# Twenty-two identity products on TensorE in the first iteration of a decoder-layer kernel

## The diff under test

TensorE's program gets a helper that multiplies the identity (128x128, float32) by itself into a bank of PSUM that nobody reads at that time, with no semaphore of its own. It is called four times, all in the first of the 16 iterations: 11 products ahead of the wait for `wosum`, 5 between `next_u(0)` and the product `p1T` by `u1`, 2 ahead of the wait for tile 0's sum, and 4 behind the product of `ctxK`.

```diff
+            def spare_products(count):
+
+                for _ in range(count):
+                    pe.matmul(SB[3][:, 0:P], ident[:], ident[:], start=True, stop=True)
+
             def fold():
 
+                spare_products(11)
                 pe.wait_ge(S["fold_step"], 2)
                 pe.wait_ge(S["wosum_step"], 7)
                 for h in range(C2):
@@ in step
                     if first(a):
                         pe.wait_ge(S["fold_step"], 4)
                         next_u(0)
+                        spare_products(5)
                     pe.wait_ge(S["p1T_ev"], a + 1)
                     pe.wait_ge(S["u_ev"], a + 1)
                     if live(1):
@@ in step
                     if live(2):
                         pe.wait_ge(S["av_done"], c + 1)
                     values(b)
+                if first(a):
+                    spare_products(2)
                 if live(0):
                     pe.wait_ge(S["ctxK_in"], 16 * (a + 1))
                     pe.wait_ge(S["x1_done"], a + 1)
                     if first(a):
                         pe.wait_ge(S["w2_in"], 48)
                     pe.matmul(B7[:, 0:D], ctxK[:], heads_last(xwk_s[:]), start=True, stop=True).then_inc(S["kp_done"], 1)
+                if first(a):
+                    spare_products(4)
                 if live(1):
                     pe.wait_ge(S["max_done"], 2 * b + 2)
                     turned_scores_of().then_inc(S["turned_done"], 1)
```

## The program it belongs to

```
x = x + attn(layernorm(x))               # 16 query heads, one shared K/V head of 128; queries are not used:
                                         #   softmax(v_lin @ k_lin.T / 128) @ v_lin, same for every head, @ Wo
x = x + xattn(layernorm(x), ctx, pos)    # 32 heads of 8, axial rotary positions, @ Wout
x = x + ffn(layernorm(x))                # 16 experts, top 4 of 2 of 4 groups, plus a shared SwiGLU of 352
```

## Where the time went without the edit

| | before |
|---|---|
| median of 3 runs | 558.13 us (557.91 to 558.71) |
| profiled execution, its own time | 558.34 us |
| its span in the trace | 556.4 us |
| TensorE (PE) busy | 485.7 us, 87% |
| VectorE (DVE) busy | 338.5 us, 61% |
| ScalarE (ACT) busy | 268.2 us, 48% |
| PE's share of the chain that ended last | 75% |
| mean granted TensorE clock | 0.965 |

### Its profile

One profiled execution on the slowest core, in us unless ns is written; L12 is line 12 of the kernel. 1 busy time (PEld: TensorE's weight loads), 2 busy tenths in 40 slices (PEclk: granted clock), 3 DMA queues, 4 the chain that ended last, 5 costly groups with the idle time before them and its releaser, 6 DMA issues.

```text
span 556.4 us, 15282 instructions
## 1 busy us (share of the span) xinstructions
PE 485.7 (87%) x4995; PEld 377.1 (68%) x4996; DVE 338.5 (61%) x1262; ACT 268.2 (48%) x763; POOL 225.5 (41%) x220
## 2 busy tenths in 40 slices
PE   3577799999999999999988769999999999999920
PEld 2354578878778788787867657767777777777710
DVE  3568798888888889888897823323333333333325
ACT  4245656677666686666845213334343433343400
POOL 1111023343234432334314604566665656565630
PEclk9999899999999999999997899999999999999975
DMA  6820223123231232322361234888766666666579
GB/s 214 233 96 2 70 70 109 62 91 100 89 98 64 89 110 80 99 74 78 110 206 56 92 101 70 153 157 148 116 111 104 110 105 107 108 109 108 82 158 333
DMA packets 56779, 62.22 MB, mean 112 GB/s; under 512 B 7664, under 2 KB 51088, under 8 KB 56720
## 3 DMA queue, kind: packets, MB, share of 16 engines
q1 hardware_dynamic: 39984, 39.95, 24.6%
q0 software_dynamic: 14448, 19.31, 20.9%
q10 hardware_dynamic: 2288, 2.18, 1.2%
HBM read 33.18 MB, written 28.23 MB: 110 GB/s over the span
## 4 chain that ended last, share of the span: by engine, by line
PE 75%; DVE 10%; ACT 6%; DMA 4%; issue 2%; SPq 1%; ACTq 0%; DVEq 0%; POOLq 0%
PE scores L1768 17%; PE scores L1777 12%; PE scores L1462 7%; PE bank L1375 6%; PE scores L1400 4%; PE bank L1385 3%; PE bank L1484 3%; PE scores L1784 3%; PE scores L1424 3%; PE bank L1496 3%; PE bank L1451 3%; PE bank L1432 3%; ACT probT L590 2%; PE bank L1512 2%; DMA prob<-in_wo 2%
## 5 line engine op out<-in xcount | busy, mean ns | idle before, releaser
L1768 PE MATMUL scores<-up_s,xn1T 128*128 x316 | 106.6, 460 | 0.7 <-ACT xn1T L746 0.7
L1777 PE MATMUL scores<-down_s,xn2T 88*128 x316 | 82.5, 383 | 0.6 <-ACT xn2T L754 0.6
L510 POOL DMA_INDIRECT acc<-yspace,xspace x40 | 62.1, 1552 | 51.3 <-DVE yspace L1342 37.1
L1337 DVE TENSOR_TENSOR xn<-xn,scores 128x176 f32<-128x176 f32 x79 | 26.7, 338 | 91.3 <-ACT xn L750 91.3
L510 POOL DMA_INDIRECT acc<-yspace,probT x39 | 60.5, 1551 | 40.0 <-DVE yspace L1342 21.8
L1768 PEld LDWEIGHTS scores<-up_s,xn1T 128*128 128x128 f32 x316 | 53.7, 190 | 17.6 <-issue 0.9
L470 POOL DMA_INDIRECT routed<-xrow,sloti x44 | 44.0, 1001 | 44.3 <-DVE sloti L957 34.2
L1777 PEld LDWEIGHTS scores<-down_s,xn2T 88*128 88x128 f32 x316 | 53.7, 190 | 6.6 <-issue 1.0
L754 ACT ACTIVATE xn2T<-scores 88x256 f32<-88x256 f32 x79 | 30.0, 380 | 57.3 <-PE scores L1784 57.3
L750 ACT ACTIVATE xn<-scores 128x176 f32<-128x176 f32 x79 | 25.1, 317 | 64.6 <-PE scores L1768 64.6
L489 POOL TENSOR_TENSOR kr<-kr,ks 128x256 f32<-128x256 f32 x16 | 11.6, 725 | 97.4 <-DVE ks L1237 97.4
(11 more groups left out here) (228 smaller groups left out, 995.1 us busy)
## 6 DMA issues: line engine op xcount, KB each, us to landing
up_s<-in_upw SPq DMA_DIRECT2D x16, 352.0 KB
xspace<-routed SPq DMA_DIRECT2D x40, 136.5 KB, 2.5
probT<-routed SPq DMA_DIRECT2D x39, 136.5 KB, 2.5
acc<-zeros SPq DMA_DIRECT2D x34, 128.0 KB, 3.0
down_s<-in_downw SPq DMA_DIRECT2D x16, 176.0 KB
routed<-pad SPq DMA_DIRECT2D x17, 136.5 KB, 3.1
xn3T_all<-acc SPq DMA_DIRECT2D x4, 512.0 KB, 6.2
out<-xres SPq DMA_DIRECT2D x4, 512.0 KB, 4.2
```

The source lines that it names most:

```text
L510: pool.indirect_dma_start(acc[k % 2], bass.IndirectOffsetOnAxis(ap=xg[k][:, D:D + 1].bitcast(I32), axis=0), y[k], None, compute_op=ALU.add ...
L1768: last = pe.matmul(SB[0][:, 0:2 * INTER], xgT[:, h * P:h * P + P], up_s[:, bass.ds(e, 1), h, :].rearrange("p a n -> p (a n)"), start=h == ...
L1777: last = pe.matmul(SB[1 + 2 * (k % 2)][:, 0:D], aT[:, h, :], down_s[:, bass.ds(e, 1), h, :].rearrange("p a n -> p (a n)"), start=h == 0, s ...
```

## Timing with the edit

Faster: a run takes 0.62% less time than it did.

| | before | with the 22 products |
|---|---|---|
| median | 558.13 us (5 runs, 556.45 to 558.98) | 554.51 us (5 runs, 552.93 to 554.88) |
| ratio, 95% interval | | 0.9938 (0.9912 to 0.9964) |
| median on another chip, ratio | 557.56 us (23 runs) | 555.90 us (12 runs): 0.9960 (0.9932 to 0.9989) |
| profiled execution, its span | 558.34 us, 556.4 us | 554.56 us, 552.7 us |
| PE busy | 485.7 us | 487.0 us |

The kernel became faster by 3.6 us, on the other chip, where the comparison was repeated with more executions, by 0.40% (2.2 us).

A forecast was written before the change was run, and what follows sets the result against it. TensorE's wait for the sum over heads, then small products at the low clock, were taken to set the end; -0.2 + 0.9 + 0.8 - 0.6 - 0.1 + 1.7 = 2.5 us saved gave 555.6 us, range 553.9 to 558.3.

The forecast's parts named there:

- The eleven products would delay the fold by 0.2 us: Ahead of the fold: eleven products in a 4.62 us gap take 5.1 us if all slow, so it starts 0.2 us later.
- The fold and the product behind it save 0.9 + 0.8 us, the five products give back 0.6: With the clock high from the fold on, it and the following product save 0.9 + 0.8 us; the five products cost 0.6.
- The last six products were to cost 0.1 us: The last six products lie in waits for the layer norm and cost about 0.1 us.
- The other eleven products hold the clock up and save 1.7 us in the next projections: If the clock is held up, the next projections' 3.67 us on the chain fall to about 2.0, saving 1.7 us.
- The gate weights cost at most a fraction of a microsecond: The next transposes need the gate weights, landed at 28.3 us; at most a fraction of a microsecond is lost.
- The shift lasts to the end: The loop behind is paced by compute, so the 2.5 us gained should last to the end.

## Looking back

### Why the kernel became faster, and how far the prediction holds

The forecast was 555.6 us (553.9 to 558.3), with 0.74 on faster; the kernel went from 558.13 to 554.51 us, ratio 0.9938 (0.9912 to 0.9964), and on a second chip to 0.9960 (0.9932 to 0.9989).

**Main cause.** The eleven products ahead of the fold of `wosum` put TensorE at 2.4 GHz before the fold starts. The fold's four instructions of 256 columns take 1.10 us instead of 2.04, the product with `wu_s` 1.13 instead of 1.84, and both lay on the chain that ended last in the trace of before. In all six traces with these eleven products the fold took 1.10 us, in all four without them 2.04. With the eleven alone, the product of `p1T` by `u1` starts 3.49 us behind the fold's start in both traces, against 5.31 and 5.38 us in two traces of before: 1.8 us.

For the whole kernel, in one set of runs on one chip the eleven alone ran at a ratio of 0.9962 (0.9931 to 0.9992) and all 22 beside them at 0.9960; in a separate set of runs the eleven alone had 0.9975 (0.9942 to 1.0009), and all but the five behind `next_u(0)` had 0.9954 (0.9928 to 0.9980). At an equal granted clock over the whole execution, the eleven alone and all 22 are an estimated 1.6 and 1.5 us faster than before in the first of these sets (standard error 0.4), which is the size of what they save at the start.

That this comes of the work in the products, and not of instructions being issued there, is shown by 22 products of 8 columns in the same places: 4.70 us of PE busy ahead of the fold, the fold still in 2.04 us, and the kernel at 1.0039 (1.0004 to 1.0074) of before.

**The eleven products would delay the fold by 0.2 us: they cost nothing.** I had them take up to 5.1 us. They took 3.62 us, since the clock rose on the way (22 instructions that stayed slow, those of 8 columns, took 4.70), and were done 0.91 us before `wosum`. In the five other traces with them they took 3.33 to 4.15 us and were done 0.33 to 1.53 us before it.

**The fold and the product behind it save 0.9 + 0.8 us, the five products give back 0.6: right within half a microsecond.** The two items shortened by 0.94 and 0.71 us. The five delay `p1T` by `u1` by 0.38 us (3.87 with them, 3.48 or 3.49 without). Net 1.44 us sooner than in the first trace of before, where I had 1.0 (my own terms add up to 0.9). The last six products were to cost 0.1 us; they cost nothing that the traces show.

**The other eleven products hold the clock up and save 1.7 us in the next projections: this step fails.** In the first pair of traces it looked true: 12.39 us from the fold's start to the scores of tile 1 before, 9.25 after. But the projections were just as fast with the eleven ahead of the fold alone (8.94 us), and in a second trace of the unchanged kernel (10.83 us). There the low time came a few microseconds later instead, at 33 to 37 us (granted 0.57); with all 22 it came there too in two of three traces (0.91 granted in 22 to 42 us). I took one execution's low stretch for a trait of the schedule. The last eleven alone ran at 0.9997 (0.9965 to 1.0030): no gain shown. In the kernel with the last eleven alone, whose work up to there is that of before, the fold ran at the low clock as well, and the clock rose nearly 2 us sooner than in before's own trace. The Trainium skill, page "TensorE: Matmul & The Clock Gate", section "What's actually happening", says that low is the default and that activity releases the clock, by a monitor that runs free of the kernel's start, so that the point of change varies from run to run by half a microsecond either way. The traces agree that full products in the wait release the clock and that the point of change varies, though here by more than the page's figure.

**The gate weights cost at most a fraction of a microsecond: right.** TensorE waited 0.17 us for them with all 22, 0.43 us without the five. VectorE waited for the last constants as well, and with all 22 the chain that ended last runs through their issue and landing (27.4 us) instead of TensorE. In these traces the projections gain nothing by coming sooner: counted from the fold's start, the next transposes begin at 9.82 us without the five, at 9.57 and 9.96 with the eleven alone and at 9.69 to 9.87 with all 22.

**The shift lasts to the end: not as I said it.** In the first pair of traces 3.1 us gained by 30 us had shrunk to 0.9 at the third group of head scores, since TensorE was low for most of 59 to 71 us (granted 0.57) where before it was low for a shorter time (granted 0.74 against 0.91 over 56 to 76 us). 2.8 us came back between the last head scores and the first expert product (38.5 us before, 35.7 after). Over all traces the third head scores come at 55.5 and 57.0 us before and at 53.8 to 54.6 us with all 22, which is 2.1 us on the mean. So that the whole forecast of 2.5 us lies near the measured 3.6 and 2.2 us is in part luck: 1.7 us of it was given for a gain that the change does not bring, and what was measured beyond the gain at the start is not tied to the change.

**What stays open.** Near 317 us both traces of before and that of the 8 columns have low time (granted 0.79), and the seven others have none, though the code there is the same; with the low time near 300 us it makes 2.6 to 3.2 us from the last head scores to the first expert product (38.4 or 38.5 us against 35.3 to 35.7). The three traces that have it are those without a full-size identity product in the first iteration, so it may be an effect of the products; it can't be one in every execution, since the kernel with only the last eleven has the saving in its trace too (35.6 us) and yet, over ten runs, is at most 1.9 us faster by its interval. I don't count it. Nor is it settled whether the true gain is nearer 3.6 or 2.2 us: where more executions were run, on another chip, those of the changed kernel span 552 to 558 us, against a difference of 2. By the estimate at an equal granted clock about 1.5 us of it come of the start; whether the rest, a slightly higher mean clock (0.9685 against 0.9668 there), comes of the change is open. Why 8 columns are slower than nothing is open too; they are an estimated 1.3 us slower at an equal granted clock as well (standard error 0.6).

### What to carry to other kernels

If TensorE waits several microseconds for something and then has a chain of small products on the path that sets the end, full-size products on data already there are worth trying in that wait, provided they end before the wait does; here eleven cost 0 us, with as little as 0.33 us to spare, and shortened 3.9 us of work (the fold and the product with `wu_s`) by 1.65 us. Five more in a wait of about half a microsecond cost 0.38 us and, with the last six, bought nothing that the measurements show. Before a low stretch in one trace is charged to the schedule, look at a second trace of the same kernel: here it lay at 26 to 30 us in one and at 33 to 37 us in the other. Where executions of one kernel differ this much, comparing them at an equal granted clock tells more than the medians alone.

### What the runs showed of the hardware that I had not expected

- An identity product of 8 columns takes TensorE hardly less time than one of 128 in these rows: at the low clock 22 instructions of 8 columns in 4.70 us (0.21 us each), against ten of 128 columns in 2.24 us (0.22 us each, a product of the shared expert at 318 us of before, granted 0.50), and at the high one ten in 1.18 us against 1.28 us.
- The granted clock in the profile reads 1.00 from the start of the span, over work that runs at 1.2 GHz: at 18 to 23 us of before four instructions of 256 columns took 1.84 to 2.04 us, at 42 us 1.03 us, both under a granted clock of 1.00. At the start, durations of equal shapes have to be read instead.
- What TensorE did before the clock fell was not the same in all traces. With the first eleven alone PE was busy 0.31 and 0.38 us in the two stretches of 1 us ahead of 32 us, and the clock was low at 32 to 36 us although PE was busy 3.86 of these 4 us. With all 22, PE was busy 3.63 of the 4 us from 55 us and 0.52 of the next one, and the clock was low from 60 us on.
